# Constant matmuls in TensorE's waits, a padded router and a merged placement in a fused image, text, attention and expert kernel

**Profiler page.** One profiled execution on the slowest core, in us unless ns is written; L12 is line 12 of the kernel. 1 busy time (PEld: TensorE's weight loads), 2 busy tenths in 40 slices (PEclk: granted clock), 3 DMA queues, 4 the chain that ended last, 5 costly groups with the idle time before them and its releaser, 6 DMA issues. The chain is left out here.

```text
span 742.7 us, 12686 instructions
## 1 busy us (share of the span) xinstructions
PE 616.8 (83%) x3284; PEld 519.0 (70%) x3285; DVE 432.3 (58%) x1258; ACT 226.4 (30%) x518; POOL 224.3 (30%) x238
## 2 busy tenths in 40 slices
PE   5487799887868999997649735999999999999993
PEld 2376356555567777775539734889898898898893
DVE  3698466646156888788356584344545545545542
ACT  0112233305234444443027222332232232232230
POOL 7200000000677700000000034255455454454452
PEclk9799999979579999999555557799999999999998
DMA  8633500000322200000005800122222222222210
GB/s 196 165 98 83 176 11 0 0 1 3 109 86 85 64 2 1 0 0 0 1 18 167 316 0 11 23 34 36 42 37 37 42 32 35 42 37 37 41 26 0
DMA packets 28368, 38.95 MB, mean 52 GB/s; under 512 B 6416, under 2 KB 24802, under 8 KB 28090
## 3 DMA queue, kind: packets, MB, share of 16 engines
q1 hardware_dynamic: 17592, 27.59, 12.6%
q0 software_dynamic: 10752, 11.08, 9.2%
HBM read 28.07 MB, written 9.76 MB: 51 GB/s over the span
## 5 line engine op out<-in xcount | busy, mean ns | idle before, releaser
L1557 POOL DMA_INDIRECT out_h<-exp_ys,exp_into x52 | 82.6, 1588 | 123.0 <-DVE exp_ys L1638 118.6
L1700 PE MATMUL ps<-down_w,exp_hT 128*128 x624 | 112.0, 329 | 1.5 <-DVE exp_hT L1627 1.1
L1700 PEld LDWEIGHTS ps<-down_w,exp_hT 128*128 128x128 f32 x624 | 100.1, 190 | 4.1 <-issue 2.0
L1591 ACT ACTIVATE exp_hs<-ps 128x768 f32<-128x768 f32 x52 | 42.1, 810 | 185.1 <-PE ps L1681 185.1
L1614 DVE COPY exp_meta<-exp_xs 128x1 f32<-128x1 f32 x52 | 8.0, 154 | 123.7 <-ACT exp_xg L1584 123.7
L1548 POOL DMA_INDIRECT exp_xs<-table,exp_row x52 | 51.5, 991 | 23.1 <-issue 15.6
L1627 DVE COPY exp_hT<-ps 128x768 f32<-128x768 f32 x52 | 49.3, 949 | 4.8 <-PE ps L1691 4.8
L1681 PE MATMUL ps<-all_upA_hi,exp_xA_hi 128*128 x104 | 41.1, 396 | 9.6 <-DVE exp_xB L1621 8.0
L1052 PE MATMUL ps<-att_wall_hi,ttt_xt_hi 128*128 128x192 f32 (+1 forms) x144 | 40.0, 362 | 6.4 <-issue 6.4
L1691 PE MATMUL ps<-all_ident,exp_hs 128*128 128x128 f32 x312 | 43.3, 276 | 0.9 <-ACT exp_hs L1591 0.9
L1691 PEld LDWEIGHTS ps<-all_ident,exp_hs 128*128 128x128 f32 x312 | 37.8, 143 | 2.5 <-ACT exp_hs L1591 1.4
(11 more groups left out here) (362 smaller groups left out, 1437.1 us busy)
## 6 DMA issues: line engine op xcount, KB each, us to landing
down_w<-in_fw SPq DMA_DIRECT2D x1, 4608.0 KB, 14.5
image_winb<-in_win SPq DMA_DIRECT2D x8, 480.0 KB, 4.2
image_w5s<-in_w SPq DMA_DIRECT2D x5, 720.0 KB, 13.1
ttt_up<-in_fw SPq DMA_DIRECT2D x16, 192.0 KB, 2.3
ttt_up<-in_fw SPq DMA_DIRECT2D x32, 96.0 KB, 2.5
table<-route_xs SPq DMA_DIRECT2D x8, 289.5 KB, 2.8
out_h<-all_h SPq DMA_DIRECT2D x16, 96.0 KB
text_later<-early_tok SPq DMA_DIRECT2D x1, 1323.0 KB
```

What stands on the lines that cost most here:

```text
L1557: pool.indirect_dma_start(out=acc, out_offset=bass.IndirectOffsetOnAxis(ap=into[:, u:u + 1], axis=0), in_=ys[:, u], in_offset=None, comput ...
L1591: nc.scalar.activation(hs[:, u].rearrange("p (b f) -> p b f", b=2), psb[:, 1024 * u:1024 * u + 1024].rearrange("p (b f) -> p b f", b=2)[:, ...
L1700: last = nc.tensor.matmul(psb[:, YC:YC + DM], hT[:, u, c], down_w[:, ds(e, 1), c].rearrange("p a d -> p (a d)"), start=(c == 0), stop=(c = ...
```

**Starting point.**

| | us |
|---|---|
| median of 3 runs | 746.4 (743.54 to 749.49) |
| the profiled execution | 744.8 |
| its span | 742.7 |
| TensorE matmul busy | 616.8 (83%) |
| TensorE weight load busy | 519.0 (70%) |
| VectorE busy | 432.3 (58%) |
| ScalarE busy | 226.4 (30%) |
| GpSimd busy | 224.3 (30%) |
| mean granted TensorE clock | 0.887 |

**Computes.**

```python
h = _L0_tok_ref(x, ...)
h = jnp.concatenate([h, _L0_txt_ref(x_txt, ...)], axis=1)
h = h + _L0_attn_ref(_layernorm(h, axis=-1), ...)
h = h + _L0_ffn_ref(_layernorm(h, axis=-1), ...)

def _L0_ffn_ref(hidden_states, ln_gamma, ln_beta, router_w, w1, w2):
    x = _layernorm(hidden_states, ln_gamma, ln_beta)
    tokens = x.reshape(-1, D)
    logits = tokens @ router_w
    probs = jax.nn.softmax(logits, axis=-1)
    topw, topi = jax.lax.top_k(probs, TOP_K)
    topw = topw / jnp.sum(topw, axis=-1, keepdims=True)
    gates = jnp.zeros((T, N_EXPERTS), dtype=tokens.dtype)
    gates = gates.at[jnp.arange(T)[:, None], topi].set(topw)
    h = jnp.einsum('td,edf->etf', tokens, w1)
    h = jax.nn.silu(h)
    y = jnp.einsum('etf,efd->etd', h, w2)
    out = jnp.einsum('te,etd->td', gates, y)
    return residual + out.reshape(Bz, Sz, D)
```

**Patch.** TensorE gets matmuls of constants (all ones by 512 columns of the constant table) whose result nothing reads: ten at the head of attention, four in its last step but one, six in its last step, two at its end, three at the start of the router, one per router step, seven before the first placement and five before the experts. The lower part of the router's weights and tokens is padded with zeros from 64 to 128 rows. The best two experts are found for six pairs at once, and for the last two pairs at the end, by maxima and comparisons. The placement's comparisons and products are merged over the two choices, with separate semaphores for slots and rows.

```diff
@@ attention, tensor
+                def warm_head(n):
+                    for _ in range(n):
+                        nc.tensor.matmul(psb[:, 2560:3072], ones[:], con[:, 0:512], start=True, stop=True)
...
                 nc.tensor.matmul(ps[LO:LOA, 4, 0:DM], cols_[0:LO, 1, 1:2], pT_lo[0:LO], start=False, stop=True).then_inc(wz_ps, 1)
+                warm_head(4)
                 pe.wait_ge(w_done, 1)
...
+                def keep_warm(n):
+                    for _ in range(n):
+                        nc.tensor.matmul(psb[:, 256 * KI:256 * KI + 512], ones[:], con[:, 0:512], start=True, stop=True)
                 def before():
                     transposes(0, 0)
+                    warm_head(1)
                     queries(0, 0, x_after=False)
                     inner(0, 0)
                     inner_rest(0, 0)
                     transposes(1, 1)
+                    warm_head(5)
                     inner(1, 1)
...
                     if more(t, 1):
                         queries(t + 1, 1 - u, x_after=more(t, 2))
+                    else:
+                        keep_warm(2)
                     outer(t, u)
                     if more(t, 2):
                         inner(t + 2, u)
+                    else:
+                        keep_warm(3)
                     back(t, u)
                     if more(t, 2):
                         inner_rest(t + 2, u)
+                    else:
+                        keep_warm(1)
                     project(t, u)
                 schedule(pe, before, step)
+                keep_warm(2)
@@ router
-            rt_hi, rt_lo = sb("rt_hi", [P, EXP]), sb("rt_lo", [LO, EXP])
+            rt_hi, rt_lo = sb("rt_hi", [P, EXP]), sb("rt_lo", [P, EXP])
-            ft_hi, ft_lo = sb("ft_hi", [P, 2, N3]), sb("ft_lo", [LO, 2, N3])
+            ft_hi, ft_lo = sb("ft_hi", [P, 2, N3]), sb("ft_lo", [P, 2, N3])
@@ router, gpsimd
+                nc.gpsimd.memset(rt_lo[LO:P], 0.0).then_inc(padded, 1)
+                pool.wait_ge(padded, 1)
+                nc.gpsimd.memset(ft_lo[LO:P], 0.0).then_inc(padded, 1)
...
-                    for n, (k, m, factor) in enumerate(((0, 1, gate), (1, 0, taken), (1, 1, gate))):
-                        nc.gpsimd.tensor_tensor(of_slot[:, u, k, :, m], in_slot[:, u, k],
-                                                factor[:, k, ds(t * 3, 3)].unsqueeze(2).to_broadcast([P, 3, SLOTS]), MUL).then_inc(pool_step, 1)
+                    nc.gpsimd.tensor_tensor(of_slot[:, u, :, :, 0], in_slot[:, u],
+                                            taken[:, :, ds(t * 3, 3)].unsqueeze(3).to_broadcast([P, 2, 3, SLOTS]), MUL).then_inc(pool_step, 1)
...
+                    nc.gpsimd.tensor_tensor(of_slot[:, u, 1, :, 1], in_slot[:, u, 1],
+                                            gate[:, 1, ds(t * 3, 3)].unsqueeze(2).to_broadcast([P, 3, SLOTS]), MUL).then_inc(pool_step, 1)
@@ router, scalar
-                        last = nc.scalar.activation(of_slot[:, u, 0, n, 0], in_slot[:, u, 0, n], ACT.Identity, bias=zeros[:, 0:1],
-                                                    scale=taken[:, 0, ds(t * 3 + n, 1)])
+                        last = nc.scalar.activation(of_slot[:, u, 0, n, 1], in_slot[:, u, 0, n], ACT.Identity, bias=zeros[:, 0:1],
+                                                    scale=gate[:, 0, ds(t * 3 + n, 1)])
@@ router, vector
-                    nc.vector.tensor_copy(logit[:], psb[:, LG + 512 * u:LG + 512 * u + 24].rearrange("p (k e) -> p k e", k=3)).then_inc(logits_out, 1)
-                    dve.drain()
-                    for k in range(3):
-                        nc.vector.max(best[:, k], logit[:, k])
-                    dve.drain()
-                    for k in range(3):
-                        nc.vector.max_index(besti[:, k], best[:, k], logit[:, k])
-                    nc.vector.tensor_copy(top[:, ds(t * 3, 3)], best[:])
-                    dve.drain()
-                    nc.vector.tensor_copy(topf[:, ds(t * 3, 3)], besti[:])
+                    nc.vector.tensor_copy(logit[:, ds(t * 3, 3)], psb[:, LG + 512 * u:LG + 512 * u + 24].rearrange("p (k e) -> p k e", k=3)).then_inc(logits_out, 1)
+                def choose(c):
+                    for k, (x, oh) in enumerate(((logit, oh1), (rest, oh2))):
+                        nc.vector.reduce_max(best[:, k, c], x[:, c], axis=AX)
+                        dve.drain()
+                        nc.vector.tensor_tensor(equal[:, c], x[:, c], of_tiles(best[:, k, c]), ALU.is_equal)
+                        dve.drain()
+                        nc.vector.tensor_tensor(equal[:, c], equal[:, c], back, MUL)
+                        dve.drain()
+                        nc.vector.reduce_max(chosen_e[:, k, c], equal[:, c], axis=AX)
+                        dve.drain()
+                        nc.vector.tensor_tensor(oh[:, c], back, of_tiles(chosen_e[:, k, c]), ALU.is_equal)
+                        dve.drain()
+                        if k == 0:
+                            nc.vector.scalar_tensor_tensor(rest[:, c], oh1[:, c], -3e38, logit[:, c], MUL, ADD)
+                            dve.drain()
+                        nc.vector.tensor_tensor(oh[:, c], oh[:, c], of_tiles(valid), MUL)
+                    nc.vector.tensor_tensor(gap[:, c], best[:, 1, c], best[:, 0, c], SUB)
+                    dve.drain()
+                    nc.vector.tensor_tensor(sel[:, c], oh1[:, c], oh2[:, c], ADD)
...
                     if more(t, 2):
                         second_norm(t + 2, u)
+                    elif t == PAIRS - 2:
+                        dve.wait_ge(iotas, 4)
+                        dve.drain()
+                        choose(slice(0, 3 * t))
                     take_logits(t, u)
...
+                choose(slice(TILES - 6, TILES))
...
-                    for k in range(2):
-                        nc.vector.tensor_tensor(in_slot[:, u, k], ...
-                        last = nc.vector.tensor_tensor(of_row[:, u, k], ...
-                    last.then_inc(one_hot, 1)
+                    nc.vector.tensor_tensor(in_slot[:, u], ... ALU.is_equal).then_inc(one_hot, 1)
+                    nc.vector.tensor_tensor(of_row[:, u], ... ALU.is_equal).then_inc(row_hot, 1)
@@ router, tensor
+                def keep_warm(n):
+                    for _ in range(n):
+                        nc.tensor.matmul(psb[:, WARM:WARM + 512], ones[:], con[:, 0:512], start=True, stop=True)
+                keep_warm(3)
                 pe.wait_ge(w_in, 48)
...
                     if more(t, 1):
                         transposes(t + 1, 1 - u)
+                    keep_warm(1)
                     logits(t, u)
...
                 def fill(t, u):
-                    pe.wait_ge(one_hot, t + 1)
+                    if t == 0:
+                        keep_warm(7)
+                    pe.wait_ge(row_hot, t + 1)
                     pe.wait_ge(slot_ready, t + 1)
-                    pe.wait_ge(number_ready, t + 1)
+                    pe.wait_ge(gate_ready, t + 1)
@@ experts, tensor
+                for _ in range(5):
+                    nc.tensor.matmul(psb[:, 2048:2560], ones[:], con[:, 0:512], start=True, stop=True)
                 pe.wait_ge(experts_in, 16)
```

More of the change, by code:

```diff
@@ L1147, in step @@
                         inner_rest(t + 2, u)
+                    else:
+                        keep_warm(1)
                     project(t, u)
                 schedule(pe, before, step)
+                keep_warm(2)
         def route_stage(ctx):
             sb, sem = tools(ctx, "route")
-            LG = 2048
-            rt_hi, rt_lo = sb("rt_hi", [P, EXP]), sb("rt_lo", [LO, EXP])
+            LG, WARM = 2048, 3072
+            rt_hi, rt_lo = sb("rt_hi", [P, EXP]), sb("rt_lo", [P, EXP])
             r1, shift, r2 = sb("r1", [P, TILES]), sb("shift", [P, TILES]), sb("r2", [P, TILES])
             xu, xs = sb("xu", [P, 2, 3, DM]), sb("xs", [P, 2, 3, ROW])
-            ft_hi, ft_lo = sb("ft_hi", [P, 2, N3]), sb("ft_lo", [LO, 2, N3])
-            top, topf = sb("top", [P, TILES, 8]), sb("topf", [P, TILES, 8])
-            logit, best, besti = sb("logit", [P, 3, EXP]), sb("best", [P, 3, 8]), sb("besti", [P, 3, 8], u32)
-            oh1, oh2, sel, pos, prod = (sb(n, [P, TILES, EXP]) for n in ("oh1", "oh2", "sel", "pos", "prod"))
+            ft_hi, ft_lo = sb("ft_hi", [P, 2, N3]), sb("ft_lo", [P, 2, N3])
+            logit, rest = sb("logit", [P, TILES, EXP]), sb("rest", [P, TILES, EXP])
+            equal, back_e = sb("equal", [P, TILES, EXP]), sb("back_e", [P, EXP])
+            best, chosen_e = sb("best", [P, 2, TILES]), sb("chosen_e", [P, 2, TILES])
+            oh, prod = sb("oh", [P, 2, TILES, EXP]), sb("prod", [P, 2, TILES, EXP])
+            oh1, oh2 = oh[:, 0], oh[:, 1]
+            sel, pos = sb("sel", [P, TILES, EXP]), sb("pos", [P, TILES, EXP])
             tot, cum, keep = (sb(n, [P, EXP, TILES]) for n in ("tot", "cum", "keep"))
@@ L1179, in route_stage @@
```

(92 more changed lines are left out.)

**Outcome.** The kernel now needs 3.4% less time.

The changed kernel takes 723.5 us as a median of four runs (715.9 to 728.04) beside 746.49 us for the kernel before: a ratio of 0.9658, with a 95% interval of 0.9565 to 0.975. The profiled execution took 721.65 us, its span is 719.9 us, and the mean granted clock rose from 0.887 to 0.957.

The account below looks back on a forecast made before the run. Where the change acts, TensorE at half clock, or its waits that let the clock fall, bound the kernel. Gains of 6 + 8 + 8 + 3 + 4 = 29 us gave 717 us; with 4 us taken off, 721 us, range 707 to 736.

Parts of the forecast that it names:

- The last two attention steps: End of attention: full clock would save 8.9 us of busy time, constants fit into waits for zh; 8 us in the sum.
- The head of attention: Start of attention: full clock would save 9.2 us; four constants exceed their wait and the clock rises late; 6 us net.
- The router: Router, running without a gap: full clock would save 14.8 us, its eight constants cost 7 us; 8 us net.
- The fear that eight-column products would bring the clock down: Router: its eight-column products may let the clock fall again in spite of one constant a step; 4 us taken off.
- The placement: Placement: GpSimd loses one of three products a pair of tiles and starts after the first comparison alone; 3 us.
- seven constants in the wait before placement: Before placement: TensorE waits 11.7 us, which takes seven constants (6.1 us).
- The choice of experts: Choice on VectorE: many small instructions replace max and index instructions; counted as nothing.
- The expert slots: First expert slots: full clock would save 4.3 us; the 4.5 us wait before takes five constants (4.3 us); 4 us net.

**Why the sum held and which of its terms did not.**

The forecast was 721 us and the kernel takes 723.5 (from 746.5, ratio 0.9658). The main cause of the gain is TensorE's clock, held up by matmuls of constants whose result nothing reads: with every one of them taken out of the changed kernel the ratio to the kernel before was 0.9867, so the constants make 2.1 of the 3.4 points, about 16 us (7 to 24 by the two intervals). The rest is work that became shorter at either clock, chiefly the placement. The traces split the 22.8 us by which the span fell: 8.0 in the last attention steps, 9.6 in the router, 5.4 in the placement, 2.0 in the first expert slots, 0.9 at the head of attention, less 1.5 for the choice of experts, 0.6 for a longer wait ahead of the experts and 1.0 in the remaining stretches together.

*The last two attention steps: right.* The forecast took their busy time times one minus the granted clock (8.9 us) and put the constants into waits that were there anyway: 8 us. From the seventh gradient to the end of attention every kernel without constants in these steps took 40.3 us and every one with them 32.3, also where only attention's constants were added to the kernel before.

*The head of attention: the size stays open.* Forecast 6 us. In the profiled execution it was 0.9; over four traces with the ten constants and four without, the stretch to the first gradient took 36.3 us instead of 43.0 in the mean, 6.7 less, but anything from 33.1 to 41.7. Whole times say less: taking the ten out left the kernel at a ratio of 0.9705, half a point or 3.5 us behind, with overlapping intervals, and attention's constants added alone to the kernel before gave 8.7 us, of which 2.7 are left for the head when the last steps (8.0) and a router slower by 2.0 are taken out. In these traces it went with whether the clock had fallen when the first constants started and whether it fell again behind the second wait: four constants took 3.5 us at full clock in one trace and 6 us in the changed kernel's, and there the clock fell again. The Trainium skill, page "TensorE: Matmul & The Clock Gate", section "What's actually happening", says that the monitor behind the clock runs freely and is not set to the kernel's start, so that the moment of a change varies. The traces agree that the moment varies: the first products of attention ran at full clock in one and at half clock in the other.

*The router: the total is near, the mechanism was incomplete.* Forecast 8 us, by the clock alone; measured 9.6. The step that failed is that padding was given no time. Padding alone, put into the kernel before, shortened the pass from 33.1 to 29.3 us at nearly the same granted clock (0.56 beside 0.55), because products on 64 rows between products on 128 followed each other 0.52 us apart and padded ones 0.43; the whole went to a ratio of 0.9966 (0.993 to 1.0003). With padding kept and all constants gone the pass took 30.5 us, in the changed kernel 23.5: that is the clock's 7 us, net of the eight constants. The Trainium skill, page "TensorEngine Tiling (Array Packing)", section "Key Properties", says that a change of the tiling mode drains TensorE. The 0.1 us a product would agree with that; that products on 64 and on 128 rows are two such modes to the chip is not shown here. The fear that eight-column products would bring the clock down in spite of a constant a step, for which the forecast took 4 us off, did not come true (granted 1.00); without the step's constant the clock fell in the second step and the pass took 28.3 us. With the head's ten constants taken out, the clock was down when the second pair's transposes began (0.42 us each), and behind the first step's constant it was back (0.27); that pass took 24.7 us.

*The placement: undersized.* Forecast 3 us for one instruction less on GpSimd, taken as mostly overhead, and an earlier start. It gave 5.4: 2.4 ahead of the first placement product and 3.1 in the eight products' chain. It is not the clock's: without any constant both stretches were the same to 0.1 us. So the forecast's seven constants in the wait before placement, priced as free, also brought nothing. Of the 2.4 us, 1.0 is the earlier start (GpSimd began 0.66 us after VectorE's first slot comparison instead of 1.67) and 0.8 the first pair's products on GpSimd (1.9 us instead of 2.7). Behind that pair GpSimd's chain shrank by the same 3.1 us (14.3 instead of 17.4). Its 24 products (first two rows, the kernel before) became 16 (last two, changed), busy 12.7 us in all instead of 14.2, and eight gaps of 0.18 us between them fell away. That GpSimd sets the pace there is read from this agreement and was not tested.

```profile
L1246 POOL TENSOR_TENSOR route_of_slot<-route_in_slot,route_gate 128x156 f32<-128x156 f32 x16 | 9.4, 589 | 55.4 <-DVE route_of_row L1434 51.7 <-POOL route_of_slot L1246 3.3 <-PE ps L1499 0.4
L1246 POOL TENSOR_TENSOR route_of_slot<-route_in_slot,route_taken 128x156 f32<-128x156 f32 x8 | 4.8, 596 | 1.4 <-POOL route_of_slot L1246 1.4
...
L1271 POOL TENSOR_TENSOR route_of_slot<-route_in_slot,route_taken 128x312 f32<-128x312 f32 x8 | 8.9, 1113 | 42.4 <-DVE route_in_slot L1468 40.3 <-POOL route_of_slot L1276 2.1
L1276 POOL TENSOR_TENSOR route_of_slot<-route_in_slot,route_gate 128x156 f32<-128x156 f32 x8 | 3.8, 480 | 1.4 <-POOL route_of_slot L1271 1.4
```

*The choice of experts: the sign was missed.* Counted as nothing, it costs 1.5 us, of which 0.5 are the many small instructions for the last two pairs (4.3 us from the last logits to the count instead of 3.8). The other 1.0 appears only where the router's pass is short (23.5 and 24.7 us): VectorE's large block for six pairs is then no longer hidden behind TensorE (5.3); in the changed kernel it ran from 398.05 to 403.5 us and ended 0.9 us after the last logits. With the lower products on 64 rows, at nearly full clock but with a pass of 28.6 us, it stayed hidden (4.3).

*The expert slots: oversized.* Forecast 4 us, with the whole stretch at full clock. In the changed kernel TensorE waited 0.98 and 0.77 us for the first slots' inputs behind the five constants, and the first up-projection, the experts' first product, ran at half clock (0.52 us a product, 0.34 in the next one). The stretch took 12.5 us instead of 14.5, and the five constants made the wait ahead of it 0.6 us longer, since they started 0.7 us behind the last placement product and took 4.4 us where the wait had been 4.5: 1.4 net.

```profile
442.70 0.52 PE L1727 MATMUL ps<-all_upA_lo,exp_xA_hi 128*128 x1
...
447.74 0.34 PE L1727 MATMUL ps<-all_upA_lo,exp_xA_hi 128*128 x1
```

In three other traces with the five constants that stretch took 13.6, 11.1 and 11.1 us, in the last two with the first up-projection at full clock, and without them 14.5 to 14.7. The five were not taken out by themselves.

That the sum came out near is in part luck: too little for the router and the placement, and 4 us taken off without need, stood against too much for the experts, a head that gave 0.9 us of its 6 in the profiled execution, and a choice that costs time.

**What to carry to other kernels.**

Where TensorE waits for a known time between dependent products, a matmul of constants that fits into the wait can hold its clock, and the gain can be estimated ahead of time as the stretch's busy time times one minus its granted clock (8.9 us in the last attention steps, of which 8.0 came); where TensorE has no wait, the constants' own time must be set against it, and where the stage behind the wait is paced by other engines, as the placement seems to be here, the constants brought nothing. Look at the row counts of neighbouring small products before the clock: padding 64 rows to 128 brought them 0.1 us closer together here at either clock. Judge a stretch whose clock differs from run to run by several traces and not by one.

**What the runs showed of the hardware that was not expected.**

- Products of 8 columns, in turn on 128 and on 64 rows, started 0.52 us apart at half clock and 0.32 us at full clock, all on 128 rows 0.43 and 0.22: the difference is about 0.1 us at either clock.
- The head of attention, the same code, took 33.1 to 41.7 us in four traces.
- The merged slot comparison on VectorE took 0.48 us before GpSimd had begun its products at 416.83 us, and 0.99 us beside them. The first row comparison, most of it already beside GpSimd's first product, took 0.95 us and the next one 1.20. No run takes GpSimd's part out of this by itself. The two rows of each, in order of time on VectorE in the changed kernel:

```profile
416.17 0.48 DVE L1468 TENSOR_TENSOR route_in_slot<-route_iota_s,route_place 128x312 f32<-128x312 f32 x1
416.57 0.95 DVE L1470 TENSOR_TENSOR route_of_row<-route_iota_r,route_place 128x768 f32<-128x768 f32 x1
417.44 0.99 DVE L1468 TENSOR_TENSOR route_in_slot<-route_iota_s,route_place 128x312 f32<-128x312 f32 x1
418.35 1.20 DVE L1470 TENSOR_TENSOR route_of_row<-route_iota_r,route_place 128x768 f32<-128x768 f32 x1
```
